# Two of sixteen scan states fed by GpSimd and by ScalarE through PSUM

**Profiler page.** One profiled execution on the slowest core, in us unless ns is written; L12 is line 12 of the kernel. 1 busy time (PEld: TensorE's weight loads), 2 busy tenths in 40 slices (PEclk: granted clock), 3 DMA queues, 4 the chain that ended last, 5 costly groups with the idle time before them and its releaser, 6 DMA issues.

```text
span 2210.0 us, 37732 instructions
## 1 busy us (share of the span) xinstructions
PE 2009.0 (91%) x12100; PEld 1474.9 (67%) x12101; DVE 1728.8 (78%) x2434; ACT 1785.6 (81%) x2873; POOL 1710.8 (77%) x962
## 2 busy tenths in 40 slices
PE   6689999999999999999999999999999987837997
PEld 3367777767777677767767676767767776624664
DVE  4378898888888888888888888887888888715665
ACT  1699888888898898989898988888989898714664
POOL 2478796968788887879797979796979888843666
PEclk9799999999999999999999999999999999967998
DMA  2111111111212111111111111211111112112231
GB/s 68 43 35 52 36 49 35 49 59 42 61 44 59 44 58 44 61 47 57 46 58 45 57 37 47 59 47 55 44 62 36 59 34 68 63 47 70 87 104 46
DMA packets 75823, 116.78 MB, mean 53 GB/s; under 512 B 12853, under 2 KB 37953, under 8 KB 75345
## 3 DMA queue, kind: packets, MB, share of 16 engines
q1 hardware_dynamic: 67394, 97.61, 14.5%
q0 software_dynamic: 8240, 16.81, 2.4%
HBM read 100.72 MB, written 20.99 MB: 55 GB/s over the span
## 4 chain that ended last, share of the span: by engine, by line
POOL 53%; issue 35%; PE 7%; DVE 2%; DMA 1%; ACT 1%; POOLq 0%; SPq 0%; DVEq 0%; ACTq 0%
POOL hb L512 35%; POOL dt L470 3%; POOL spt L476 3%; POOL rstd L453 2%; POOL ob L489 2%; PE y L952 2%; POOL state L505 2%; POOL ob L481 1%; POOL ob L493 1%; POOL ob L499 1%; POOL out L594 1%; DMA hb<-x_rows,row 1%; PE y L954 1%; PE turn L952 1%; PE turn L812 1%
## 5 line engine op out<-in xcount | busy, mean ns | idle before, releaser
L512 POOL TENSOR_TENSOR hb<-hb,cc 128x2048 f32<-128x2048 f32 x256 | 1165.8, 4554 | 93.6 <-DVE hb L1035 77.9
L1035 DVE TENSOR_TENSOR_SCAN hb<-dA,state,bx 128x512 f32<-128x512 f32 x768 | 968.4, 1272 | 191.7 <-PE bx L862 183.0
L666 ACT ACTIVATE dA<-dt,neg_a 128x512 f32<-128x512 f32 x1024 | 734.9, 718 | 177.0 <-DVE hb L1035 174.1
L862 PEld LDWEIGHTS bx<-params,v 128*128 128x128 f32 x4096 | 485.0, 142 | 456.0 <-issue 277.9
L675 ACT ACTIVATE v<-uT,bT 128x512 f32<-128x512 f32 x1024 | 727.2, 710 | 0.0
L862 PE MATMUL bx<-params,v 128*128 128x128 f32 x4096 | 632.8, 277 | 67.4 <-ACT v L675 38.1
L877 PE MATMUL y<-params,hb 128*128 128x128 f32 x4096 | 612.3, 276 | 11.2 <-POOL hb L512 11.2
L877 PEld LDWEIGHTS y<-params,hb 128*128 128x128 f32 x4096 | 486.0, 143 | 12.3 <-POOL hb L512 12.3
L1035 DVE TENSOR_TENSOR_SCAN hb<-dA,bx 128x512 f32<-128x512 f32 x256 | 309.1, 1214 | 84.6 <-PE bx L862 67.3
L812 PE MATMUL turn<-xr,conv_diag 128*128 128x512 f32 x512 | 260.0, 595 | 0.0
L505 POOL COPY state<-hb 128x4 f32<-128x4 f32 x192 | 36.4, 189 | 224.7 <-DVE hb L1035 223.1
(11 more groups left out here) (124 smaller groups left out, 2072.2 us busy)
## 6 DMA issues: line engine op xcount, KB each, us to landing
cc<-c_scratch SPq DMA_DIRECT2D x256, 256.0 KB, 3.2
xf<-in_x SPq DMA_DIRECT2D x16, 512.0 KB, 4.0
xb<-in_x SPq DMA_DIRECT2D x16, 512.0 KB, 5.1
x_rows<-ob SPq DMA_DIRECT2D x16, 512.0 KB, 3.5
xc<-in_ffn_w SPq DMA_DIRECT2D x1, 2048.0 KB
out<-dt,row POOLq DMA_INDIRECT x92, 2.4
w_in<-in_in_w SPq DMA_DIRECT2D x1, 1024.0 KB, 8.1
w_out<-in_out_w SPq DMA_DIRECT2D x1, 512.0 KB, 6.7
```

The source lines that it names most:

```text
L512: nc.gpsimd.tensor_tensor(hb[:, g % HB], hb[:, g % HB], cc[:, j % NCC:j % NCC + 1, :].broadcast_to([P, ND, T]), ALU.mult).then_inc(hc_done, 1)
L666: nc.scalar.activation(dA[:, unit % NDA, :], dt[c % 2][:, d, :], ACT.Exp, scale=neg_a[:, d, g:g + 1]).then_inc(da_done, 1)
L862: last = nc.tensor.transpose(bx[unit % 2][:, P * m:P * (m + 1)], v[j % NV][:, m, P * d:P * (d + 1)], eye[:])
L1035: nc.vector.tensor_tensor_scan(hb[:, g % HB, n % ND, :], dA[:, unit % NDA, :], bx[unit % 2][:], state[:, n:n + 1] if c % PER else 0.0, ALU ...
```

**Timings so far.**

| what | value |
|---|---|
| median of 3 runs | 2211.05 us (2210.96 to 2213.64) |
| profiled execution: its time / its span | 2211.81 us / 2210.0 us |
| TensorE (PE) busy | 2009.0 us, 91% |
| TensorE weight loads (PEld) busy | 1474.9 us, 67% |
| VectorE (DVE) busy | 1728.8 us, 78% |
| ScalarE (ACT) busy | 1785.6 us, 81% |
| GpSimd (POOL) busy | 1710.8 us, 77% |
| granted clock of TensorE, 500 to 800 us | 1.00 |
| chunk period, the same product of GpSimd in two chunks that follow each other | 817.28 - 701.37 = 115.9 us |

**Reference program.**

```python
xc = silu(conv(xr) + conv_b)                       # xr, z from in_proj
dt_in, Bm, Cm = split(xc @ x_proj_w.T)             # 16, 16 and 16 columns
dt = softplus(dt_in @ dt_proj_w.T + dt_proj_b)
dA = exp(dt[..., None] * A)                        # 512 channels x 16 states
dBx = dt[..., None] * Bm[:, :, None, :] * xc[..., None]
h = dA_t * h + dBx_t                               # over the tokens, in order
y = einsum('bds,bs->bd', h, C_t)
out = (y + xc * D) * silu(z) @ out_proj_w.T
...
ffn = x @ W[tile(position)] + b[tile(position)]
```

**Patch.** For states 4 and 7 of every chunk, the product of u with B is no longer made by ScalarE and TensorE. The row of B is spread over the partitions by a DMA, as the row of C is, and GpSimd multiplies all four blocks of u with it into a buffer of v, two states before the scan. ScalarE writes the decays of these two states into the two PSUM banks instead of the ring, when the scan two units back has ended. The scan then reads its decays from PSUM and its product from SBUF.

```diff
+DIRECT = (4, 7)
...
+def rows_read():
+
+    found = []
+    for c in range(NCH):
+        for g in range(G):
+            if G * c + g:
+                found.append(("C", G * c + g - 1))
+            if g + 2 in DIRECT:
+                found.append(("B", G * c + g + 2))
+    return found + [("C", G * NCH - 1)]
+
+
+ROWS = rows_read()
+ROW_AT = {row: i for i, row in enumerate(ROWS)}
+
+
+def direct(j):
+    return j % G in DIRECT
+
+
+def n_direct(j):
+
+    return sum(direct(i) for i in range(max(j, 0)))
+
+
+def n_ringed(unit):
+
+    return max(unit, 0) - ND * n_direct(max(unit, 0) // ND) - (max(unit, 0) % ND if direct(max(unit, 0) // ND) else 0)
+
+
+RINGED = [unit for unit in range(UNITS * NCH) if not direct(unit // ND)]
...
+        by_unit = lambda t: t[:, :, :].rearrange("p a b -> p (a b)").rearrange("p (d t) -> p d t", d=ND)
...
             def store_c(k):
                 sp.wait_ge(xp_out, k + 1)
-                sp.dma_start(bc[k % 2], dbl[R + NS:R + 2 * NS, :]).then_inc(bc_stored, 16)
-
-            def load_c(j):
-                wait(sp, hc_done, j - NCC + 1)
+                sp.dma_start(bc[k % 2], dbl[R:R + 2 * NS, :]).then_inc(bc_stored, 16)
+
+            def load_row(i):
+                what, j = ROWS[i]
+                if i >= NCC:
+                    read, of = ROWS[i - NCC]
+                    if read == "C":
+                        sp.wait_ge(hc_done, of + 1)
+                    else:
+                        sp.wait_ge(bp_done, n_direct(of) + 1)
                 sp.wait_ge(bc_stored, 16 * (j // G + 1))
-                src = bc[j // G % 2, j % G:j % G + 1, :].broadcast_to([P, T])
-                sp.dma_start(cc[:, j % NCC], src).then_inc(c_loaded[j % NCC], 16)
+                at = j % G + (NS if what == "C" else 0)
+                src = bc[j // G % 2, at:at + 1, :].broadcast_to([P, T])
+                sp.dma_start(cc[:, i % NCC], src).then_inc(c_loaded[i % NCC], 16)
...
+            def times_b(j):
+
+                i = ROW_AT["B", j]
+                pool.wait_ge(u_done, ND * (j // G + 1))
+                if direct(j - NV):
+                    pool.wait_ge(scan_done, ND * (j - NV + 1))
+                else:
+                    pool.wait_ge(bx_done, ND * (j - NV + 1 - n_direct(j - NV + 1)))
+                pool.wait_ge(c_loaded[i % NCC], 16 * (i // NCC + 1))
+                nc.gpsimd.tensor_tensor(by_unit(v[j % NV]), u[:, :, :],
+                                        cc[:, i % NCC:i % NCC + 1, :].broadcast_to([P, ND, T]), ALU.mult).then_inc(bp_done, 1)
...
             def beside(c, g):
 
+                if g + 2 in DIRECT:
+                    times_b(G * c + g + 2)
...
+                if direct(unit // ND):
+                    act.wait_ge(scan_done, unit - 1)
+                    nc.scalar.activation(bx[unit % 2][:], dt[c % 2][:, d, :], ACT.Exp,
+                                         scale=neg_a[:, d, g:g + 1]).then_inc(dp_done, 1)
+                    return
+                r = n_ringed(unit)
+                if r >= NDA:
+                    act.wait_ge(scan_done, RINGED[r - NDA] + 1)
+                nc.scalar.activation(dA[:, r % NDA, :], dt[c % 2][:, d, :], ACT.Exp,
...
             for c in range(NCH):
                 for n in range(UNITS):
                     unit = UNITS * c + n
-                    if unit + LEAD < UNITS * NCH:
+                    if direct(unit // ND):
+                        decay(unit)
+                    if unit + LEAD < UNITS * NCH and not direct((unit + LEAD) // ND):
                         decay(unit + LEAD)
                     j = G * c + n // ND + 1
-                    if j < G * NCH:
+                    if j < G * NCH and not direct(j):
...
-                    turn_v(c, n)
+                    if not direct(n // ND):
+                        turn_v(c, n)
...
-                dve.wait_ge(da_done, unit + 1)
-                dve.wait_ge(bx_done, unit + 1)
-                nc.vector.tensor_tensor_scan(hb[:, g % HB, n % ND, :], dA[:, unit % NDA, :], bx[unit % 2][:],
+                if direct(unit // ND):
+                    dve.wait_ge(dp_done, ND * n_direct(unit // ND) + n % ND + 1)
+                    dve.wait_ge(bp_done, n_direct(unit // ND) + 1)
+                    decays, product = bx[unit % 2][:], by_unit(v[unit // ND % NV])[:, n % ND, :]
+                else:
+                    dve.wait_ge(da_done, n_ringed(unit) + 1)
+                    dve.wait_ge(bx_done, n_ringed(unit) + 1)
+                    decays, product = dA[:, n_ringed(unit) % NDA, :], bx[unit % 2][:]
+                nc.vector.tensor_tensor_scan(hb[:, g % HB, n % ND, :], decays, product,
...
```

More of the change, by code:

```diff
@@ L129, in sandwich @@
              ffn_w, ffn_b, out):
-    bc = nc.dram_tensor("c_scratch", [2, NS, T], F32, kind="Internal").ap()
+    bc = nc.dram_tensor("c_scratch", [2, 2 * NS, T], F32, kind="Internal").ap()
     x1_rows = nc.dram_tensor("x1_rows", [SEQ, BATCH * DM], F32, kind="Internal").ap()
@@ L275, in sandwich @@
         bx_done = sem("bx_done")
+        bp_done = sem("bp_done")
+        dp_done = sem("dp_done")
         state_saved = sem("state_saved")
@@ L402, in _ @@
             store_c(0)
-            for j in range(3):
-                load_c(j)
+            for i in range(ROW_AT["C", 3]):
+                load_row(i)
             load_x(2)
@@ L419, in _ @@
                         load_x(c + 3)
-                    if G * c + g + 3 < G * NCH:
-                        load_c(G * c + g + 3)
+                    j = G * c + g + 3
+                    if j < G * NCH:
+                        for i in range(ROW_AT["C", j], ROW_AT["C", j + 1] if j + 1 < G * NCH else len(ROWS)):
+                            load_row(i)
                     if g == 8 and c == NCH - 1:
@@ L475, in times_x @@
                 pool.wait_ge(xc_done, ND * (k + 1))
+                wait(pool, bp_done, n_direct(G * k))
                 nc.gpsimd.tensor_tensor(u[:, d, :], dt[k % 2][:, d, :], xc[k % 2][:, d, :], ALU.mult).then_inc(u_done, 1)
@@ L507, in times_c @@
             def times_c(c, g):
-                j = G * c + g
+                i = ROW_AT["C", G * c + g]
                 if c % PER != PER - 1:
                     pool.wait_ge(state_saved, saves(c, g))
-                pool.wait_ge(c_loaded[j % NCC], 16 * (j // NCC + 1))
+                pool.wait_ge(c_loaded[i % NCC], 16 * (i // NCC + 1))
                 nc.gpsimd.tensor_tensor(hb[:, g % HB], hb[:, g % HB],
-                                        cc[:, j % NCC:j % NCC + 1, :].broadcast_to([P, ND, T]), ALU.mult).then_inc(hc_done, 1)
+                                        cc[:, i % NCC:i % NCC + 1, :].broadcast_to([P, ND, T]), ALU.mult).then_inc(hc_done, 1)
+            def times_b(j):
[5 more added lines that the diff above has]
+                    pool.wait_ge(bx_done, ND * (j - NV + 1 - n_direct(j - NV + 1)))
+                pool.wait_ge(c_loaded[i % NCC], 16 * (i // NCC + 1))
+                nc.gpsimd.tensor_tensor(by_unit(v[j % NV]), u[:, :, :],
+                                        cc[:, i % NCC:i % NCC + 1, :].broadcast_to([P, ND, T]), ALU.mult).then_inc(bp_done, 1)
             def beside(c, g):
+                if g + 2 in DIRECT:
+                    times_b(G * c + g + 2)
                 if g in (0, 1) and c >= 3:
@@ L630, in leave @@
                     wait(act, filled["U"], NT * k)
+                    wait(act, bp_done, n_direct(G * k))
                     act.wait_ge(d_relu, count(job, k))
@@ L641, in leave @@
                     if k:
-                        act.wait_ge(v_done, NT * (G * k - 1) + d + 1)
+                        act.wait_ge(v_done, NT * (G * k - 1 - n_direct(G * k - 1)) + d + 1)
                     nc.scalar.copy(uT[:, d, :], src[:]).then_inc(u_out, 1)
@@ L664, in decay @@
                 act.wait_ge(dt_done, ND * (c + 1))
-                wait(act, scan_done, unit - NDA + 1)
-                nc.scalar.activation(dA[:, unit % NDA, :], dt[c % 2][:, d, :], ACT.Exp,
+                if direct(unit // ND):
[7 more added lines that the diff above has]
+                nc.scalar.activation(dA[:, r % NDA, :], dt[c % 2][:, d, :], ACT.Exp,
                                      scale=neg_a[:, d, g:g + 1]).then_inc(da_done, 1)
@@ L673, in scale_u @@
                 act.wait_ge(bt_out, k + 1)
-                wait(act, bx_done, ND * (j - NV + 1))
+                if j >= NV and direct(j - NV):
+                    act.wait_ge(scan_done, ND * (j - NV + 1))
+                else:
+                    wait(act, bx_done, ND * (j - NV + 1 - n_direct(j - NV + 1)))
                 nc.scalar.activation(v[j % NV][:, m, :], uT[:, m, :], ACT.Copy,
@@ L858, in turn_v @@
                 j = G * c + g
-                pe.wait_ge(v_done, NT * (j + 1))
+                pe.wait_ge(v_done, NT * (j + 1 - n_direct(j)))
                 wait(pe, scan_done, unit - 1)
@@ L1007, in leave @@
                 elif what == "B":
-                    wait(dve, v_done, NT * G * (k - 1))
```

(4 more changed lines are left out.)

**After the run.** Slower: a run takes 0.73% more time than it did.

The changed kernel takes 2227.91 us (median of 22 runs, 2215.38 to 2264.09) against 2212.22 us before (22 runs): ratio 1.0073, 95% interval 1.0057 to 1.0089. It is slower by about 16 us. One of the 22 runs, the one of 2264.09 us, is over 1.5% above the fastest and is left out of the ratio. The prediction was 2271 us: the direction was right, the size nearly four times too large.

A forecast was written before the change was run, and what follows sets the result against it. TensorE, fullest in the chunk loop, and ScalarE, gapless around states 7 and 8, were taken to limit in turn. State 7's loss of 81 us, perhaps a quarter taken back, gave plus 60 us: 2271 us, range 2215 to 2310.

The forecast's parts named there:

- Decays lose their lead: States 4 and 7: decays no longer made four units ahead; ScalarE does little in states 3 and 6, then twelve operations.
- Three rounds of 3.7 us: State 7: scan, VectorE's softplus part, Abs and decay wait in turn, adding some 5.4 us a chunk, 81 us over fifteen.
- State 4 comes out even: State 4: costs ScalarE about 1 us; TensorE's saved time there returns about as much.
- A quarter is taken back by states 5 and 6: States 6 and 5 run earlier and take back perhaps a quarter of the 81 us, leaving plus 60 us.
- 78 us if all of TensorE's time came home: Eight units a chunk lose four transposes each: 4.9 us a chunk, 78 us in the kernel, if all came home.
- GpSimd runs late and catches up: GpSimd's two added 4.55 us multiplications a chunk: late by about 2 us, caught up within two states; TensorE reads ten units later.

**Why the prediction was right in direction and wrong in size.**

The main cause of the slowdown: the decays of state 7 can no longer be made in state 6. They moved behind the Abs of unit 27 (the second of the four that ScalarE does for softplus of the next chunk), into a stretch that ScalarE works through without a gap, and lengthened it from 9.93 to 12.23 us; chunks 4 to 10 lost 2.06 to 2.35 us each in states 7 and 8. With ScalarE's four multiplications for state 8 moved from that stretch into state 6 it was 9.84 us again and the kernel took 2202.1 us instead of 2227.9. With the change in state 7 alone it took 2251.5 us, in state 4 alone 2191.6 us, against 2214 and 2217 us of the kernel before beside them.

- *Decays lose their lead, ScalarE is idle in state 6 and crowded in state 7, and nothing behind gives it back.* Right. The trace shows gaps of 5.72 and 1.14 us in state 6 and none in state 7.
- *Three rounds of 3.7 us, each scan, VectorE's part of softplus, Abs, decay, one behind the other; 5.4 us a chunk.* This is the step that failed. It took VectorE's part to stand after the scan of its unit, as the description of the kernel ahead of it does. In both traces it stands before it: for unit 28 at 720.35 us in the changed kernel, its scan at 721.00, and at 721.85 before the change, its scan at 722.49. So the Abs finds its input ready one unit earlier and no closed round forms: the Abs of units 27 and 28 start 2.43 us apart (719.36 and 721.79) and not 3.7, with ScalarE busy in between, and the scans of state 7 start 2.3, 2.2 and 1.8 us apart (means over chunks 4 to 10). What remains is the plain cost of four more operations in ScalarE's queue, 4 x 0.61 = 2.4 us, measured as 2.30. Over 15 chunks that is 34 us, not 81; with state 7 changed alone the kernel lost 37 us. No run had the other order, so that the order alone keeps the round open is argued from the traces and not tested.
- *State 4 comes out even.* Missed: states 3 and 4 gained 1.00 us a chunk, 16 us in the kernel. With state 4 changed alone the kernel was 1.1% faster. ScalarE has four decays more in state 4 as well, but no softplus behind them, and their cost does not show in the times of the states.
- *A quarter is taken back by states 5 and 6.* It was not: state 5 gave 0.00 and state 6 0.21 us.
- *78 us if all of TensorE's time came home.* About 16 did, in states 3 and 4. In state 4 VectorE's gating of the output between the scans fills the time that the transposes leave, and in state 7 ScalarE sets the pace.
- *GpSimd runs late and catches up, and TensorE doesn't notice.* Right for the first 15 chunks: TensorE and its weight loads waited 3.5 us in all for GpSimd's products, 0.8 us of it between 500 and 1700 us, and no scan waited for one.

The corrected sum is 34 us lost in states 7 and 8, less 16 us in states 3 and 4, less 3 us in state 6, plus 3 us in the last chunk: 18 us, against 16 measured. In the two profiled executions the first term is 29 us, as the clock of the kernel before fell in three chunks and they lost only 0.5 us each; there the sum is 14 us and the spans differ by 12.8. The last chunk has no softplus and still is 3.4 us longer. There a scan waits 0.86 us for GpSimd's product, and from the end of the gating (yg) it takes 5.8 us to the scan of unit 32, at the lower clock, instead of 3.8; no run took this chunk apart.

The fall of TensorE's clock in state 7 was not foreseen. Where it lasts 3.4 or 10.2 us it costs the changed kernel nothing that shows in its trace: both give the same chunk period. With matmuls on zeros put back into state 7, one of the chunks of 117.2 us ran without any fall, as long as those with one. A fall of 17.1 us made its chunk 2.0 us longer, and executions with a lower mean clock took longer; how much of the 16 us that is stays open.

**What to carry to other kernels.**

An operation that loses its lead is paid where it lands, so count what the engine's queue already holds there: the same edit gained 1.0 us in state 4 and lost 2.3 us in state 7. Before building a chain of waits across engines, read from the timeline which of two operations of one unit comes first; with the wrong order of a scan and the operation beside it the estimate was 5.4 us a chunk, and 2.3 us were measured. When an edit opens a gap in the queue that limits the kernel, move later work of that queue into it: here that turned 0.7% slower into 0.6% faster.

**What the runs showed of the hardware.**

A scan on VectorE with both operands in SBUF took 1.25 us while GpSimd was idle and up to 5.47 us when it was issued during a product of GpSimd; with one operand in PSUM it took at most 1.28 us beside the same products. Where such a scan with both operands in SBUF started just before a product, the product took 5.36 to 5.42 us instead of 4.5. The granted clock fell to 1.2 GHz at about 720 us of the changed kernel although TensorE is shown busy for all of the five microseconds before; it had 22 matmuls in them; before the change, in the same 5 us, it had 31 and the clock did not fall. With matmuls on zeros in that place the granted clock stayed at 1.00 up to a wait of 2.96 us and fell behind it in one chunk; in two others, with a wait of the same 2.96 us, it did not fall.
